# An expert stage's mixing matmuls, begun one place later in TensorE's order

### What does this kernel compute?

```python
logits = jnp.einsum('bmd,npd->bmnp', x, phi_n)
D = jax.nn.softmax(logits, axis=1)
C = jax.nn.softmax(logits.reshape(bsz, m, n * p), axis=-1)
Xs = jnp.einsum('bmd,bmnp->bnpd', x, D)              # slots: 64 experts x 16 per image
hdn = _layernorm(Xs, ln_g[:, None, :], ln_b[:, None, :])
hdn = jnp.einsum('bnpd,ndh->bnph', hdn, w1) + b1[:, None, :]
hdn = jax.nn.gelu(hdn, approximate=False)
Ys = jnp.einsum('bnph,nhd->bnpd', hdn, w2) + b2[:, None, :]
Ys = Ys.reshape(bsz, n * p, d)
Y = jnp.einsum('bsd,bms->bmd', Ys, C)                # the mixing
```

### What was edited?

Two shifts by one in `mixes_at`, with the same shift in `uses_to_output` and in the first late mixing:

```diff
-        FIRST_MIX = 5
+        FIRST_MIX = 6
...
-            at = 2 * (k - FIRST_MIX) + place - 1
+            at = 2 * (k - FIRST_MIX) + place
...
-            return 2 * (k + 1) + max(0, 2 * (min(k + 1, STEPS_E - 1) - FIRST_MIX) + 1)
-
-        late_mixes = range(2 * (STEPS_E - 1 - FIRST_MIX) + 1, len(MIXES))
+            return 2 * (k + 1) + max(0, 2 * (min(k + 1, STEPS_E - 1) - FIRST_MIX) + 2)
+
+        late_mixes = range(2 * (STEPS_E - 1 - FIRST_MIX) + 2, len(MIXES))
```

### What did one profiled run look like?

The page is one execution under the profiler, slowest core; times in us unless marked ns, Lnnn a source line. Parts: engine busy times, 40 slices in busy tenths (PEclk is TensorE's granted clock), DMA queues, the critical chain, the costliest instruction groups (busy, mean ns, idle before and its releaser), DMA issues. The chain is left out here.

```text
span 797.4 us, 13640 instructions; the slowest of 8 cores (790.4 to 797.4 us)
## 1 busy us (share of the span) xinstructions
PE 709.7 (89%) x5160; PEld 634.1 (80%) x5160; DVE 483.7 (61%) x1628; ACT 322.9 (41%) x876; POOL 167.7 (21%) x141
## 2 busy tenths in 40 slices
PE   4678999999989899999999999988499699699896
PEld 3456879888888688979797988878399699699795
DVE  4346656765676488989888888975633234133225
ACT  1132333333314565657484848563134222132211
POOL 3353464435520001111111111010101201101112
PEclk9877999999999999999999999996699899899999
DMA  9200000000000800101000010100499989599422
GB/s 201 51 1 10 13 8 3 11 1 1 1 1 2 245 3 2 41 1 41 2 40 21 21 41 1 41 2 40 131 294 284 298 245 274 159 244 285 99 51 77
DMA packets 44859, 65.51 MB, mean 82 GB/s; under 512 B 2641, under 2 KB 35191, under 8 KB 44504
## 3 DMA queue, kind: packets, MB, share of 16 engines
q1 hardware_dynamic: 35210, 58.19, 25.4%
q10 hardware_dynamic: 9584, 6.45, 3.8%
HBM read 50.84 MB, written 7.50 MB: 73 GB/s over the span
## 5 line engine op out<-in xcount | busy, mean ns | idle before, releaser
L2189 ACT ACTIVATE exp_hid<-exp_psum,expw_vectors 128x128 f32<-128x128 f32 x192 | 51.4, 399 | 132.2 <-PE exp_psum L2089 132.2
L1550 ACT ACTIVATE ad_weights<-token_psum,ad_npk 98x98 f32<-98x98 f32 x192 | 59.8, 393 | 16.3 <-DVE ad_npk L1699 16.2
L2121 PE MATMUL exp_psum<-exp_y_tile,mix_weights 128*98 128x193 f32 x256 | 50.5, 350 | 16.3 <-POOL exp_y_tile L2049 16.3
L1342 PE MATMUL token_psum<-ad_kT,ad_qT 96*98 96x196 f32 (+1 forms) x384 | 63.1, 299 | 0.0
L2049 POOL TENSOR_TENSOR exp_y_tile<-exp_y_tile,exp_b 128x768 f32<-128x768 f32 x14 | 23.1, 1674 | 180.2 <-DMA exp_y_tile<-exp_y 180.2
L1256 POOL TENSOR_TENSOR ad_s_rstd<-ad_s_veps,ad_mhalf 128x2 f32<-128x2 f32 x32 | 22.3, 696 | 178.9 <-DVE ad_s_veps L1765 178.9
L2121 PEld LDWEIGHTS exp_psum<-exp_y_tile,mix_weights 128*98 128x98 f32 x256 | 43.5, 176 | 19.0 <-POOL exp_y_tile L2049 17.2
L2229 DVE COPY exp_y<-exp_psum 128x384 f32<-128x384 f32 x32 | 17.8, 558 | 62.4 <-PE exp_psum L2112 62.4
L1409 PE MATMUL token_psum<-ad_d_xnT,ad_phi 96*128 96x196 f32 x256 | 51.3, 347 | 0.6 <-ACT ad_d_xnT L1575 0.6
L1451 PE MATMUL token_psum<-ad_d_xn,ad_d_weights 98*128 98x193 f32 x256 | 51.3, 339 | 0.0
L514 PE MATMUL token_psum<-tm_m_xnT,tm_moe 97*96 97x196 f32 (+1 forms) x256 | 50.4, 347 | 0.0
(11 more groups left out here) (252 smaller groups left out, 1584.1 us busy)
## 6 DMA issues: line engine op xcount, KB each, us to landing
expw_w<-in_soft_w SPq DMA_DIRECT2D x19, 1152.0 KB, 14.1
exp_w<-in_soft_w SPq DMA_DIRECT2D x13, 1152.0 KB, 14.4
exp_y_tile<-exp_y ACTq DMA_DIRECT2D x64, 96.0 KB, 8.6
slots<-ad_slot_in SPq DMA_DIRECT2D x7, 768.0 KB, 3.3
expw_x<-slots SPq DMA_DIRECT2D x8, 384.0 KB, 12.4
exp_x<-slots SPq DMA_DIRECT2D x8, 384.0 KB, 12.2
tm_xp<-in_patches SPq DMA_DIRECT2D x8, 196.0 KB, 2.5
out<-exp_acc SPq DMA_DIRECT2D x8, 147.0 KB
```

The costliest lines, as they stand in the source:

```text
L1342: nc.tensor.matmul(o, qT[:, g, j, t * TP:(t + 1) * TP], kT[:, g, 0:(t + 1) * TP], start=t == 0, stop=True, skip_group_check=True)
L1550: ins = nc.scalar.activation(weights[:, j, columns], ps[0:TP, j, columns], ACT.Exp, bias=npk[:, t, h:h + 1])
L2121: mm = nc.tensor.matmul(ps[0:TP, bank, t * (D + 1):(t + 1) * (D + 1)], mix_weights[:, n, tile, tokens], y_tile[tile % Y_BUFS][:, n], start ...
L2189: ins = nc.scalar.activation(hid[k % 2][:, m, e], ps[0:128, HIDS + e, m * ROWS:(m + 1) * ROWS], ACT.Gelu, bias=b_1[:, k * GE + e, m:m + 1])
```

### How fast was the old version?

| | |
|---|---|
| median of the runs | 798.9 us |
| the profiled execution | 799.17 us |
| its span on the slowest core (core 7) | 797.4 us |
| spans of the other cores | 790.4 to 796.3 us |
| TensorE, matmuls busy | 709.7 us, 89% |
| VectorE busy | 483.7 us, 61% |
| ScalarE busy | 322.9 us, 41% |
| GpSimd busy | 167.7 us, 21% |

### What happened to the run time?

The kernel now needs 2.6% less time.

| | before | after |
|---|---|---|
| median of the runs | 798.34 us (10 runs) | 778.36 us (11 runs) |
| ratio, 95% interval | | 0.9737, 0.9719 to 0.9756 |
| profiled execution | 799.17 us | 774.48 us |
| its span, slowest core | 797.4 us (core 7) | 772.7 us (core 0) |

The account below looks back on a forecast made before the run. TensorE was taken to be the path through the expert stage: last output at 750.88, plus 1.8 for a new wait, 12.2 to the first sum and 12.4 behind it, gives a 777.3 us span; with 1.8 around it, 779 us, range 775 to 786.

Parts of the forecast that it names:

- The three waits: TensorE's idle time ahead of the first mixing of each round, for GpSimd's bias on a tile: all 16.31 us go.
- The room that was forecast for round one: Time from tile 1 being free to its first mixing at step 6: 0.8 us, or 2.6 with the new wait.
- rival (c): One round's mixing still waits for its tile, bringing back wait and slow work: 7.6 us more, 786.6; chance 0.14.
- The slow work: TensorE's work at 1.2 GHz behind the three waits: the remaining 6.54 us of the earlier last output.
- Path to the last output: TensorE from step 5 to output(15): without any wait it ends at 750.88 against 775.03, 24.15 us earlier.
- The new wait: TensorE ahead of step 7's transposes, for slots still in transfer: 1.8 us, with 0 taken for lost clock.
- Rival (a): The slots of step 7 come in time, so no new wait there: 777 us; chance 0.08.
- Rival (b): The wait for step 7's slots drops TensorE's clock: 1.3 us more, 780.3, up to 782; chance 0.12.
- The rate of the queue: SyncE's loads with DMA engines full: 289 GB/s, 10.9 us a set; step 8's slots land 639.5, due 643.7.
- Rival (d): Loads become the bound in steps 7 to 15, each waiting and losing clock; at 240 GB/s 803 us; chance 0.06.
- The tail: Behind the last output: first sum after 12.2 us, 2.2 later than before, held by VectorE's additions; then 12.4 as before.
- The sum: Whole kernel: span 777.3 us plus 1.8 around it, 779 us, 2.5% less than 798.9; forecast's chance 0.60.

Follow-up runs that it names:

- e2: Changed kernel with mixing 0 alone put back to place 1 of step 5; ratio 0.9831, 785.2 us.
- e1: Kernel before, its order kept, with 24, 24 and 14 throw-away matmuls on TensorE ahead of the three waiting mixings; ratio 0.991, 791.5 us.
- e4: Changed kernel unaltered, run again on another occasion; ratio 0.9728, median 776.73 us.
- e10: Changed kernel unaltered, run again on the same chip as e9; ratio 0.9722, median 776.42 us.
- e8: Changed kernel with 384 KB more per step on SyncE's queue, copied to an unread place in HBM; ratio 0.9782, median 781.08 us.
- e5: Changed kernel with the four late mixings right after the last output and all eight mix_last behind them; ratio 0.9728.
- e3: Changed kernel with every mixing one more place later, five of them behind the last output; ratio 0.9734.
- e9: Changed kernel with late mixings first, slots issued ahead of the matrix, and only four mix_last ahead of tile 7; ratio 0.9682, median 773.73 us.

### Why was the prediction right, and where it missed?

**The three waits.** Forecast: all go, 16.31 us. They went on the slowest core, and e2 shows that putting one back brings its wait back. The room that was forecast for round one (0.8 us without a wait for slots, 2.6 with it) was as thin as it said: on core 0, with 1.62 us for the slots, the mixing came 2.6 us behind the tile; on four of the cores without such a wait it came 0.2 to 0.7 us behind it, and on core 4 there was no room left:

```profile
628.82 1.55 PE L2121 MATMUL exp_psum<-exp_y_tile,mix_weights 128*98 128x193 f32 x8 [0.20 <-POOL exp_y_tile L2049]
```

This is the only trace of rival (c), a round that still waits, in the three profiled runs of the change: 0.20 us, and no slow mixing behind it.

**The slow work.** Forecast: 6.54 us as a remainder, put down to the clock. e1 shows it by itself: about 7 us for the clock alone. It isn't spread evenly, as rival (c) priced it. The half output behind the second wait of the kernel before takes longest:

```profile
692.16 3.74 PE L2112 MATMUL exp_psum<-exp_w,exp_hid 128*128 128x192 f32 x12
```

Behind the first and the third wait it takes 2.25 and 2.27 us, in a step without a wait 2.11. With the three mixings, 3 x 1.34, the records of core 7 add up to 4.0 + 1.9 = 5.9 us of slow work, 0.6 short of the remainder. e2's wait, 7.14 us with 1.34 + (3.59 - 2.11) = 2.8 of slow work, less the 1.6 of the wait for slots that it replaces, makes the 8.3 of its rows, against 6.1.

**Path to the last output.** Forecast from the start of step 5: 130.01 us and 1.8 of a new wait, 131.8. Measured 748.15 - 616.32 = 131.83.

**The new wait.** Forecast 1.8 us, no clock lost: measured 1.62 on the slowest core, the transposes behind it 0.66 us against 0.60, granted clock 1.00. Rival (a), slots in time, is true of 5 of 8 cores in this run and in e4, and of 6 in e10; but in all three the core that ends last is one that waits (1.62, 0.76 and 1.20 us), so it does not set the time. Rival (b) fell: neither this wait nor e8's, up to 2.19 us, cost clock. Nor did the prediction's choice rest on a bound: between these and the waits of 3.15 us and more, each of which was followed by a mixing of 2.89, lies, in this stage, a single one, 2.56 us on core 5 of the kernel before, and the mixing behind it took 2.19 us, the half output after that 3.19 instead of 2.11. The rule of the Trainium skill, "TensorE: Matmul & The Clock Gate", Part 1, that the slow clock is the default state and activity lifts it, read as if any standing still had its price, would have made the sum 1.3 us too high.

**The rate of the queue: a miss.** The prediction took 289 GB/s for a full queue and gave the slots of step 8 a lead of 4.2 us. In the stretches shown of the change the DMA engines moved 299 to 321 GB/s, and yet the lead was smaller, not larger. Issue of the slots of step 8 on SyncE's queue to landing, after, which answers to the earlier trace rows:

```profile
expw_x<-slots SPq DMA_DIRECT2D x1, 384.0 KB, 17.0
```

They were issued at 620.36, landed 17.0 us later at 637.4, and were due at 639.13: 1.7 us of lead. The step that failed is that their landing, 13.9 us in the earlier trace rows, would stay. ScalarE's queue shows what had moved beside them, first in the kernel before, then after:

```profile
640.09 4.22 ACTq L2177 DMA_DIRECT2D exp_y_tile<-exp_y  x4
```

```profile
626.36 2.52 ACTq L2177 DMA_DIRECT2D exp_y_tile<-exp_y  x4
```

Without the wait at the mixing, the moves of step 4's results start while those slots are still under way; before, they started only when the slots had landed. The DMA queues between the landing of step 7's slots and that of step 8's show what this does (packets, MB, share of the 16 engines' time; q1 is SyncE's queue, q10 ScalarE's, whose 0.39 MB are the four moves). First before, core 7, 632 to 639.5 us, 379 GB/s in all:

```profile
q1 hardware_dynamic: 1902, 2.84, 104.4%
```

Then after, core 0, 627.3 to 637.4 us, 307 GB/s in all:

```profile
q1 hardware_dynamic: 1796, 2.68, 88.7%
q10 hardware_dynamic: 576, 0.39, 17.9%
```

SyncE's queue alone moved its 2.8 MB in 7.5 us; with the moves beside it, 2.7 MB took 10.1. So 289 GB/s was no rate of a full queue but a mean over stretches with moves and without, and which transfers run side by side is what the change altered. That this is the cause fits all rows, but no run isolates it. The miss cost nothing, since the lead was large enough; in the run of e4 one core did wait for the slots of step 8, 0.16 us. The Trainium skill, "DMA: Bandwidth & Descriptors", section Bandwidth, gives some 358 GB/s for each core with both of an HBM domain streaming. This case lies on either side of it: 379 with SyncE's queue alone, 289 to 321 in the longer stretches shown, with moves among them.

**Rival (d)** was priced too high. With 12% more asked of the queue (e8) the waits came, but the whole came to 4 to 5 us more, and no wait cost clock, where the rival charged every one 1.34 us of it.

**The tail.** Forecast 12.2 us from last output to first sum and 12.4 from there on; measured 12.28 and 772.7 - 760.43 = 12.27. That VectorE's fourth addition, not a DMA, holds both the bias and `mix_last` of image 6, is shown by e5: with the addition earlier by order alone, the bias began 3.9 us earlier behind the last output, TensorE's wait of 0.74 us was gone, and the first sum came 1 us earlier.

**The sum.** 779 against 778.36; from step 5 on, 131.8 + 12.2 + 12.4 = 156.4 forecast and 156.4 measured. That the absolute time agrees as well as this is in part luck: it also takes the start of step 5 from one run, and this start differs from run to run (616.32, 619.93 and 619.44 us on the slowest core of the three profiled runs of the change); the two repeats had medians of 776.7 and 776.4.

### What carries over to other kernels?

Where one engine is the path, compare, for each wait, how late the data are with how much of that engine's own work can be put in front of the instruction that waits: the wait goes whole as soon as that work is longer, and more distance buys nothing (e3). Add to the wait the work behind it that runs on a lower clock; here that was about a third of the gain (e1). Then ask which transfers the wait had covered (a rate read over a stretch holds for the transfers that ran side by side in it), and what other queue's transfers now start beside them; and a step that is pushed behind the end costs its own length there, unless the order of the tail is chosen anew (e5, e9).

### What did the runs show of the hardware?

TensorE stood still for up to 2.19 us in the midst of dense work and kept its granted clock at 1.00, while waits of 3.15 to 7.14 us were each followed by a mixing of 2.89 instead of 1.55 us; throw-away matmuls in the wait kept it at 1.55. How much more ran slowly behind such a wait differed: the half output behind the mixing, 2.11 us elsewhere, took 2.2 to 3.8. One wait between these, 2.56 us, was followed by a mixing of 2.19 and a half output of 3.19.

A full share of the DMA engines' time is not a rate. Between 600 and 668 us, on all cores before and after, stretches of 4 us in which the two queues' packets took 100% of the engines or more moved 376 GB/s on average (259 to 394) where ScalarE's queue had under 1%, 266 (226 to 327) where it had 20 to 30%, and 244 (216 to 287) where it had more. Its packets are smaller, 0.7 KB on average against 1.5 in the rows above; whether it is their size that does it, no run tells.
